# GpSimd's first-level masks behind VectorE's last U0 tile, and spare products moved ahead of the output projection

### Which function is being tuned?

```python
M = jnp.where(strict_lower, jnp.einsum('bhncd,bhnmd->bhncm', kbc, kc), 0.0)
T = jax.scipy.linalg.solve_triangular(eye + M, jnp.broadcast_to(eye, M.shape), lower=True, unit_diagonal=True)
u = T @ vc
w = T @ kbc
...
p = p / jnp.sum(p, -1, keepdims=True)
o = p[..., 0:1] * local_short + p[..., 1:2] * local_long + p[..., 2:3] * delta_out + p[..., 3:4] * v_direct
o = o + jax.nn.sigmoid(conv_res_logit)[None, None, :, None] * local_short
o = _rmsnorm(o, norm_w)
o = o.reshape(b, l, H * DV) @ o_w.T
```

### What does the change do?

GpSimd's masks of level 1 wait for all four U0 tiles (which themselves come after the gram matrices that the masks read). Of the spare products, 13 instead of 9 stand before the first half, none between the halves, and 5 instead of 4 after the second.

```diff
-            spare_products(4, 9)
+            spare_products(4, 13)
             for half in range(2):
                 pe.wait_ge(S["mix_ready"], half + 1)
...
                 last.then_inc(S["o_ps"], 1)
-                spare_products(4, 4)
+            spare_products(4, 5)
...
             for lv in range(1, LEVELS):
                 for t in range(NT):
                     n = (lv - 1) * NT + t
-                    pool.wait_ge(S["gram_ready"], 2 * (t // 2) + 2)
-                    if lv > 1:
+                    if lv == 1:
+                        pool.wait_ge(S["u0_ready"], NT)
+                    else:
                         pool.wait_ge(S["p_ps"], n - NT + 1)
```

### What does the profiler show before the change?

The page is one execution under the profiler, slowest core; times in us unless marked ns, Lnnn a source line. Parts: engine busy times, 40 slices in busy tenths (PEclk is TensorE's granted clock), DMA queues, the critical chain, the costliest instruction groups (busy, mean ns, idle before and its releaser), DMA issues. The chain is left out here.

```text
span 2439.6 us, 36690 instructions
## 1 busy us (share of the span) xinstructions
PE 1972.1 (81%) x13072; PEld 1442.7 (59%) x13072; DVE 1732.4 (71%) x5838; ACT 573.5 (24%) x1027; POOL 417.8 (17%) x336
## 2 busy tenths in 40 slices
PE   5789891899898927998989459989894497699996
PEld 3676441776783416856944248569441384488885
DVE  2787799988675999986768999867579982212221
ACT  2343231022242310122424100324321001122221
POOL 2043000001550000005500000054000000334443
PEclk9689995898899967988999769999997598799998
DMA  8301011022010201131001010410010100178886
GB/s 196 67 1 21 14 48 69 2 70 50 20 22 0 57 5 71 33 72 36 9 13 44 18 70 2 104 35 1 9 35 26 70 2 35 53 209 211 219 215 147
DMA packets 158663, 145.26 MB, mean 60 GB/s; under 512 B 102510, under 2 KB 133842, under 8 KB 156386
## 3 DMA queue, kind: packets, MB, share of 16 engines
q1 hardware_dynamic: 114658, 74.11, 11.8%
q10 hardware_dynamic: 26752, 49.89, 6.5%
q0 software_dynamic: 17088, 19.10, 4.5%
HBM read 120.71 MB, written 24.46 MB: 60 GB/s over the span
## 5 line engine op out<-in xcount | busy, mean ns | idle before, releaser
L2051 POOL DMA_INDIRECT rows_d<-xn,slot_u x48 | 47.5, 990 | 1537.8 <-DVE slot_u L2017 1524.3
L1695 PE MATMUL bank<-arena 128*128 128x256 f32 x1024 | 250.3, 394 | 0.0
L1669 PE MATMUL bank<-xT,arena 128*128 128x512 f32 x512 | 225.7, 594 | 2.3 <-ACT arena L643 2.3
L1710 PE MATMUL bank<-arena 128*128 128x32 f16 x4096 | 157.3, 192 | 68.5 <-DVE arena L1585 68.5
L1695 PEld LDWEIGHTS bank<-arena 128*128 128x128 f32 x1024 | 192.5, 195 | 22.9
L1710 PEld LDWEIGHTS bank<-arena 128*128 128x128 f16 x4096 | 152.6, 117 | 86.9 <-DVE arena L1585 62.7
L2202 DVE TENSOR_SCALAR arena<-bank,arena 128x256 f32<-128x256 f32 x76 | 37.8, 540 | 217.3 <-PE bank L2144 217.3
L873 DVE SCALAR_TENSOR_TENSOR arena<-arena,long_w 128x512 f32<-128x512 f32 x248 | 175.6, 769 | 0.2
L1413 POOL TENSOR_TENSOR arena<-arena,level_mask 128x512 f32<-128x512 f32 x96 | 137.8, 1440 | 218.8 <-SPq L2275 118.7
L1669 PEld LDWEIGHTS bank<-xT,arena 128*128 128x128 f32 x512 | 97.0, 190 | 121.2 <-issue 113.4
L1678 PE MATMUL bank<-ident,arena 128*128 128x128 f32 x48 | 12.3, 429 | 185.8 <-DVE arena L1553 106.4
(11 more groups left out here) (364 smaller groups left out, 3835.6 us busy)
## 6 DMA issues: line engine op xcount, KB each, us to landing
arena<-in_W ACTq DMA_DIRECT2D x76, 512.0 KB, 4.2
arena<-in_fir_long SPq DMA_DIRECT2D x8, 2048.0 KB, 11.7
arena<-in_downT SPq DMA_DIRECT2D x64, 256.0 KB, 2.7
arena<-in_up SPq DMA_DIRECT2D x16, 1024.0 KB, 8.2
arena<-rows_d ACTq DMA_DIRECT2D x38, 256.0 KB, 3.6
arena<-in_W SPq DMA_DIRECT2D x8, 1024.0 KB, 8.6
rows_d<-arena SPq DMA_DIRECT2D x15, 256.0 KB, 4.5
arena<-in_wq SPq DMA_DIRECT2D x1, 2048.0 KB, 9.4
```

The lines of the kernel that those rows point to most:

```text
L1669: last = nc.tensor.matmul(B[n % 2][:, :], tab_d[:, (n // 2) % 2, n % 2, k, :], xT[:, k, :], start=(k == 0), stop=(k == KD - 1))
L1695: last = nc.tensor.matmul(B[6 + t % 2][:, 0:D], grid[:, j, t * P:(t + 1) * P], tab_u[:, j, :], start=(j == 0), stop=(j == XC - 1))
L1710: last = nc.tensor.matmul(B[n % 4][:, t * YC:(t + 1) * YC], hx[:, t // SIDE, :, t % SIDE], hw[:, i, t // SIDE, :, t % SIDE], start=(i == 0 ...
```

### How fast was the old version?

| | before |
|---|---|
| time, median of 3 runs | 2440.54 us (2439.87 to 2440.87) |
| the profiled execution | 2441.46 us |
| its span | 2439.6 us |
| TensorE busy | 1972.1 us (81%) |
| VectorE busy | 1732.4 us (71%) |
| ScalarE busy | 573.5 us (24%) |
| GpSimd busy | 417.8 us (17%) |
| mean granted TensorE clock | 0.88 |

### Faster or slower?

Faster: a run takes 1.1% less time than it did.

| | before | after |
|---|---|---|
| time, median of 4 runs | 2440.7 us (2439.87 to 2442.26) | 2412.7 us (2411.48 to 2420.51) |
| span of the profiled execution | 2439.6 us | 2412.0 us |
| mean granted TensorE clock | 0.880 | 0.879 |

The ratio of the times is 0.9888, with a 95% interval of 0.9876 to 0.9900: the change takes 28 us off, where 35.5 us were forecast. The time lies inside the stated range of 2394 to 2417 us, near its slow end.

A forecast was written before the change was run, and what follows sets the result against it. The prediction took chains of waits at attention's start (VectorE's U0 tiles) and end (the output's second half) as the bound. Gains of 15.6 and 18.4 us sum to 34, perhaps one or two more from the clock: 2405 us, range 2394 to 2417.

The forecast's parts named there:

- the eight U0 operations fall from 9.4 to 5.5 us: Start of attention: without the masks alongside, VectorE's eight operations take 8 x 0.69 us, saving 3.9 us a sequence, 15.6 in all.
- the first mask is done before the copy of T: Start of attention: the first mask, at most 1.7 us, runs beside the last transpose and copy, which already take 1.94 us.
- it is turned right behind VectorE's last multiplication: Output projection: TensorE turns the mixture's second half at 1768.7 instead of 1773.28, no longer behind four spare products.
- 4.6 us a sequence, 18.4 in all: End of attention: gain from starting the second half of the output projection sooner, with four spares moved ahead of the first.
- four spares, priced at 4.18 us: Ahead of the first half: four moved spares just about fill TensorE's 4.58 us of idle time without delaying that half.
- warmer clock: First half of the output projection: after the moved spares it finds a warmer clock; its turn took 1.12 us against 0.60.
- The clock may give back one or two more: Whole kernel: TensorE's clock may add one or two us of gain beyond the 34 us sum.
- 15.6 + 18.4 = 34 us: Whole kernel: the U0 gain plus the second-half gain over four sequences; nothing later absorbs it.
- The way to end slower: Thirteen spares at half clock take about 22 us instead of 11, delaying both halves: 2456 us; chance of slower 0.03.

### Why was the prediction right in direction and too large in size?

The main cause of the outcome, 28 us less (2440.7 to 2412.7 us), is two waits that the change shortens in every one of the four sequences: VectorE's for GpSimd's masks, 4.0 us a sequence, and its wait for the second half of the output projection, 2.4 to 3.6 us a sequence. The forecast was 35.5 us less. With the masks moved alone the kernel took 2425.3 us against 2441.84 us for the kernel before beside it; with the spare products moved alone it took 2423.3 us.

- **The masks held VectorE up, and only while they ran.** Forecast: the eight U0 operations fall from 9.4 to 5.5 us, 3.9 us a sequence. Measured: 5.4 us, 4.0 us a sequence, and with the masks alone all 16 of the second operations took 0.69 us. With two of the four masks put back beside the U0 operations, exactly two of the eight stretched again, to 1.63 and 1.75 us. The Trainium skill, page "SBUF — State Buffer", section "SBUF: two separate sides", says that GpSimd and a VectorE operation with two SBUF inputs contend for one port pair as "an exclusive lock, not a bandwidth split". These traces agree: of the eight operations four ran at their full speed and four were stretched, each by 0.94 to 1.07 us, one for each mask.
- **The delayed masks cost the first product nothing, and the levels a little.** Forecast: the first mask is done before the copy of T. Measured: it is, by 0.4 us, and the first product follows the last U0 by 1.94 us before and after. Not forecast: between the last U0 and the end of the mixture 1.4, 0.3, 0.2 and 0.6 us were lost, 2.5 us in all. In the first sequence TensorE idled 1.44 us for VectorE's update of T, since small operations of VectorE ran beside the delayed masks (the last section shows them).
- **The second half no longer stands behind four spare products.** Forecast: it is turned right behind VectorE's last multiplication. Measured: that ends at 1745.72 and the turn starts at 1745.78. This step held.
- **The step that failed: "4.6 us a sequence, 18.4 in all".** Measured, it was worth 3.6, 2.4, 2.5 and 3.1 us, 11.6 in all. Two things were mis-sized. First, 4.6 us was read from the last sequence alone; before, the second half was turned 3.75, 4.20, 4.27 and 4.65 us behind the mixture, 16.9 us together. Second and larger, the step priced the second half's output products at the 1.99 us that they took before, at full clock. They took 3.44 to 3.68 us in three of four sequences, 4.8 us together. Before, the clock fell over the first half, ahead of which TensorE had idled 4.58 us, and was full again behind the four spares between the halves. The forecast had four spares, priced at 4.18 us, just about fill that idle time. But the 4.18 us were partly at half clock: at full clock thirteen take 11.43 us where nine took 7.99, so four fill 3.44 us. TensorE therefore still idles 1.15 us ahead of the first half, and 1.46 us between the halves where the spares were, with 0.68 us inside each half. That these gaps let the clock fall is shown by filling them, with one more spare ahead and one between: none of eight sequences in two kernels had half clock there, where nine of twelve had with the gaps; which of the two gaps matters was not isolated. The changed kernel with the gaps filled took 2402.3 us instead of 2412.7; of the 14.3 us between the two profiled executions 4.9 lie at the second half. The forecast's "warmer clock" for the first half came about in three sequences (products of 1.99 us instead of 3.78) and was worth nothing, since VectorE waited for the second half anyway.
- **"The clock may give back one or two more".** It gave and took. With five spares behind the second half instead of four TensorE idles 0.40 us instead of 1.50 ahead of the search in the last sequence, and the search's first ten products ran in 4.56 us at a granted clock of 1.00, instead of 6.26 us at 0.72: 1.5 us in the first sequence and 1.7 in the others, 6.6 in all. The five kernels with five spares there took 4.56 us in all 20 sequences, the two with four took 6.1 to 6.3 us in seven of eight; no run moved the fifth spare alone. Between the search and the state-space layer's first scan input 4.9 us were lost again, 1.2 of them in the third sequence, where a turn of eight took 1.94 us instead of 1.06. Why the clock is low there now was not isolated.
- **The sum.** Forecast 15.6 + 18.4 = 34 us, and one or two from the clock. Measured over the four sequences: 16.1 (U0) - 2.5 (to the mixture's end) + 11.6 (second half) + 6.6 (search) - 4.9 (to the first scan input) = 26.9 us, of the 27.6 us between the spans. For the last two the forecast had only the one or two from the clock. That the 6.6 and the 4.9 us nearly cancel, so that the time stayed inside the range, is partly luck.
- **The way to end slower**, thirteen spares at half clock, did not come about: the 26 instructions of the thirteen spares took 11.43 us in each sequence, back to back and at full clock.

The Trainium skill, page "TensorE: Matmul & The Clock Gate", section "What's actually happening", says that throttled is the default state "and activity releases the throttle". These traces agree on what activity does: the granted clock over the second half was 0.68 with gaps of 1.15 and 1.46 us around the first half, and 1.00 with gaps of 0.29 and 0.60.

### What carries over to other kernels?

When GpSimd and VectorE work side by side and one of them is on the critical path, look at the times of like operations with and without the other: 0.69 against 1.63 to 1.75 us gave the whole price of one overlap. Moving GpSimd's work behind the critical operations is then worth that wait for each operation, as long as its first result isn't needed sooner. Place spare matmuls so that they end just before the next real work in each idle gap; here that mattered in gaps of 1.15 and 1.46 us. After removing spares from one place, price the work behind that place at half clock too, and check whether anyone waits for it. And read a wait in every sequence before multiplying it: here the last one was the longest.

### What did the hardware show that was not expected?

GpSimd's masks hold up tiny operations too. In the first three sequences VectorE works out row numbers behind the last U0, and these now run beside the masks. Before, and then after, from the timelines of the second sequence:

```profile
647.30 0.16 DVE L538 TENSOR_SCALAR id_ge<-ids_f 128x4 f32<-128x4 f32 x1
647.37 0.17 DVE L537 TENSOR_SCALAR id_low<-ids_f 128x4 f32<-128x4 f32 x1
647.45 0.16 DVE L538 TENSOR_SCALAR id_ge<-ids_f 128x4 f32<-128x4 f32 x1
```

```profile
637.15 1.25 DVE L538 TENSOR_SCALAR id_ge<-ids_f 128x4 f32<-128x4 f32 x1
638.31 0.15 DVE L537 TENSOR_SCALAR id_low<-ids_f 128x4 f32<-128x4 f32 x1
638.38 1.24 DVE L538 TENSOR_SCALAR id_ge<-ids_f 128x4 f32<-128x4 f32 x1
```

Operations on four elements a partition, with a single tensor input, take 1.24 us instead of 0.16, every second one. In the three kernels with all masks late the median of the `id_ge` operations is 1.24 us, in the three with all masks early 0.16. So it goes with the masks; that it is the same port pair as for the U0 operations was not tested. VectorE starts the last operation of this group 8.5 us behind the start of its last U0 instead of 2.0 (644.73 against 636.26, and 648.43 against 646.42), and only then its first update of T (644.84). The update thereby came 0.4 us later behind the last U0 in the second and third sequences, 1.5 us later in the first, and no later in the last, which has no such operations. In the first sequence, where TensorE's products were done sooner, TensorE waited for it:

```profile
140.01 0.69 DVE L1286 TENSOR_TENSOR arena<-arena,bank 128x512 f32<-128x512 f32 x1
...
140.75 0.66 PE L1149 MATMUL bank<-ident,arena 128*128 128x128 f32 x4 [1.44 <-DVE arena L1286]
```

The clock also reacts to more than the stretch at hand. With the spares of the changed kernel and two of the four masks early again, half clock lay on the first half's products in three sequences and never on the second's, where in the changed kernel it lay on the second's in three. A change at the start of attention can thus be worth a microsecond and a half more or less a sequence at its end.
